# Three heads instead of four between scores and the product with V, and the probabilities brought back on ScalarE's queue

### What does this kernel compute?

```python
def _L1_cond_ref(x, timestep_embed, ada_w, ada_b, qkv_w, qkv_b, out_w, out_b, ffn_w1, ffn_b1, ffn_w2, ffn_b2):
    ...
    ada = (timestep_embed @ ada_w + ada_b)[:, None, :]
    shift1, scale1, gate1, shift2, scale2, gate2 = jnp.split(ada, 6, axis=-1)
    x1 = _ln(x) * (1.0 + scale1) + shift1
    qkv = (x1 @ qkv_w + qkv_b).reshape(Bc, Tc, 3, H, DH)
    q, k, v = (qkv[:, :, 0], qkv[:, :, 1], qkv[:, :, 2])
    attn = jnp.einsum('bthd,bshd->bhts', q, k) * scale
    attn = jax.nn.softmax(attn, axis=-1)
    attn_out = jnp.einsum('bhts,bshd->bthd', attn, v).reshape(Bc, Tc, INNER)
    attn_out = attn_out @ out_w + out_b
    x = x + gate1 * attn_out
    x2 = _ln(x) * (1.0 + scale2) + shift2
    h = jax.nn.gelu(x2 @ ffn_w1 + ffn_b1, approximate=False)
    x = x + gate2 * (h @ ffn_w2 + ffn_b2)
    return x
x = x + _L0_cond_ref(x, 1, ...)      # x plus a layer norm of x and a small attended row
x = x + _L1_cond_ref(x, cond_2048, ...)
return x
```

### What does the change do?

LAG goes from 4 to 3: D(n - 3) is computed in step n. In a clump, the scores now come after the first tile of Y, and D comes last, behind Y and V; the X transposes of the next batch stand between V's tiles instead of Y's. `bring_back`, with the same waits, moves from SyncE to ScalarE: for head n it stands behind ScalarE's last exponential of head n + 1, or behind Q(n + 2) if step n + 1 is a clump. The pieces of layer norm and of weight splitting that hang on these tiles move with them.

```diff
--- before.py
+++ after.py
@@ -31,7 +31,7 @@
 PAIRS = ((HI, HI), (HI, LO), (LO, HI))
 SLOTS = B * HG
 NH = G * SLOTS
-LAG = 4
+LAG = 3
 SLOTS_D = 3
 
 
@@ -67,22 +67,23 @@
     steps = x(0, 0)
     for n in range(HG):
         steps += [("K", n), ("Q", n)]
-        steps += v(0) + v(1) if n == 0 else v(n + 1) if n < HG - 1 else x(0, 1)
+        steps += v(0) + v(1) if n == 0 else v(n + 1) if n < HG - 1 else x(0, 1) + d(0)
         steps += s(n)
     for n in range(HG, NH):
         g, b, h = head(n)
         steps += [("K", n), ("Q", n)]
         if n in (NH - 4, NH - 3):
             steps += x(1, 0, 2 * (n - NH + 4), 2 * (n - NH + 4) + 2)
-        steps += d(n - LAG) + s(n)
-        if clump(n):
+        if not clump(n):
+            steps += d(n - LAG) + s(n)
+        else:
             y, vv = clump_tiles(n)
+            steps += y[:1] + s(n) + y[1:]
             if g == 0 and b < B - 1:
-                steps += vv + y[:2] + x(0, b + 1, 0, 2) + y[2:3] + x(0, b + 1, 2, 4) + y[3:]
-            elif n < NH - 1:
-                steps += vv + y
+                steps += vv[:2] + x(0, b + 1, 0, 2) + vv[2:3] + x(0, b + 1, 2, 4) + vv[3:]
             else:
-                steps += y + vv + d(n - LAG + 1)
+                steps += vv
+            steps += d(n - LAG)
 
     def hh(u, j0=0, j1=4):
         return [("H", u, j) for j in range(j0, j1)]
@@ -91,7 +92,7 @@
         return [("Z", u, i) for i in range(i0, i1)]
 
     steps += hh(0, 0, 2) + d(NH - 3) + hh(0, 2, 4) + d(NH - 2) + x(1, 1) + z(0, 0, 2) + d(NH - 1) + z(0, 2, 4)
-    steps += hh(1) + x(1, 2) + [("Y", G - 1, B - 1, i) for i in range(TT)]
+    steps += hh(1) + [("Y", G - 1, B - 1, i) for i in range(TT)] + x(1, 2)
     steps += z(1, 0, 2) + hh(2) + z(1, 2, 4) + x(1, 3) + z(2) + hh(3)
     for u in range(3, B * JG):
         steps += (hh(u + 1) if u + 1 < B * JG else []) + z(u)
@@ -130,12 +131,17 @@
 
 ACT_EXTRA, DVE_EXTRA = {}, {}
 for _n in range(NH):
+    if _n + 2 < NH:
+        put(ACT_EXTRA, ("Q", _n + 2) if clump(_n + 1) else ("S", _n + 1, TT - 1), ("back", _n))
+    else:
+        put(ACT_EXTRA, ("H", 0, 2 * (_n - NH) + 5), ("back", _n))
     put(ACT_EXTRA, ("Q", LAG - 1) if _n == 0 else ("O", _n - 1), *[("cut", _n, j) for j in range(TT)])
-    _next = clump_tiles(_n)[1][:2] if clump(_n) else (("K", _n + 1), ("Q", _n + 1))
+    _next = clump_tiles(_n)[0][1:3] if clump(_n) else (("K", _n + 1), ("Q", _n + 1))
     put(DVE_EXTRA, ("S", _n, 2), ("inv", _n, 0))
     put(DVE_EXTRA, ("S", _n, 3), ("inv", _n, 1), ("inv", _n, 2))
     put(DVE_EXTRA, _next[0], ("inv", _n, 3), ("turn", _n, 0))
-    put(DVE_EXTRA, _next[1], ("turn", _n, 1), ("turn", _n, 2), ("turn", _n, 3))
+    put(DVE_EXTRA, clump_tiles(_n)[1][1] if _n in (7, 11) else _next[1],
+        ("turn", _n, 1), ("turn", _n, 2), ("turn", _n, 3))
 
 
 def put_stage0(b, sums, affs, hats):
@@ -149,11 +155,11 @@
 for _b in (2, 3):
     _n = HG * _b
     _y, _v = clump_tiles(_n - 1)
-    put_stage0(_b, [("O", _n - 8)] * 2 + [("O", _n - 7)] * 2, [("O", _n - 6), ("O", _n - 5), _v[0], _v[1]],
-               [_v[2], _v[2], _v[3], _v[3]])
+    put_stage0(_b, [("O", _n - 7)] * 2 + [("O", _n - 6)] * 2, [("O", _n - 5), ("S", _n - 1, 3), _y[1], _y[1]],
+               [_y[3], _y[3], _v[0], _v[0]])
 RES_AT = [clump_tiles(NH - 9)[0], clump_tiles(NH - 5)[0], [("Z", 0, i) for i in range(TT)],
           [("Y", G - 1, B - 1, i) for i in range(TT)]]
-HAT1_AT = [[("O", NH - 10)] * 2 + [("O", NH - 9)] * 2, [("V", G - 1, B - 1, i) for i in range(TT)],
+HAT1_AT = [[("O", NH - 9)] * TT, [("V", G - 1, B - 1, i) for i in range(TT)],
            [("H", 1, i) for i in range(TT)], [("H", 2, i) for i in range(TT)]]
 for _b in range(B):
     for _i in range(TT):
@@ -425,15 +431,6 @@
                     sp.dma_start(p_mid[n % SLOTS_D, :, :, q, :].rearrange("s k e -> k s e"),
                                  prob[SQ * q:SQ * q + SQ, n % 2].rearrange("p (s e) -> p s e", s=S // SQ)).then_inc(p_stored[n % 2], 16)
 
-            def bring_back(n):
-
-                sp.wait_ge(p_stored[n % 2], 16 * TT * (n // 2 + 1))
-                for j in range(TT):
-                    if n:
-                        sp.wait_ge(c_lo, TT * (n - 1) + j + 1)
-                    sp.dma_start(rawT[:, j, :], p_mid[n % SLOTS_D, TT * j:TT * j + TT].rearrange("s k q e -> (s k) (q e)")) \
-                        .then_inc(p_loaded[j], 16)
-
             sp.dma_start(cond_sb, cond).then_inc(small_loaded, 16)
             sp.dma_start(bias_rows[0:48, :], qkv_b.rearrange("(r c) -> r c", c=P)).then_inc(small_loaded, 16)
             sp.dma_start(bias_rows[48:64, :], ffn_b1.rearrange("(r c) -> r c", c=P)).then_inc(small_loaded, 16)
@@ -539,14 +536,10 @@
                 if n == NH - 5:
                     sp.wait_ge(xx_stored, 16)
                     load_x_back(1)
-                if n > 1:
-                    bring_back(n - 2)
                 others(n)
             send_out(NH - 1)
-            bring_back(NH - 2)
             sp.wait_ge(res_done, TT * 2)
             load_gate(3, 2)
-            bring_back(NH - 1)
             sp.wait_ge(raw_free, R_MLP + 2)
             load_x_back(2)
             sp.wait_ge(c_lo, TT * NH)
@@ -725,7 +718,7 @@
                 if m == 7 and g:
                     split_pieces(MO, MO, 4 * g + 3, range(3, 4))
                 for t in range(TT):
-                    if n >= LAG - 1:
+                    if n >= LAG - 1 and not clump(n):
                         low_part(n - LAG + 1, t)
                 for t in range(TT):
                     if m == 15 and g < G - 1 and t < 2:
@@ -764,14 +757,17 @@
                 if n == NH - 1:
                     used("Q", n)
                     split_pieces(MQ, FFN_AT[0][0], R_MLP)
-            for n in range(NH - LAG + 1, NH):
-                if n == NH - 3:
+                if clump(n):
+                    for t in range(TT):
+                        low_part(n - LAG + 1, t)
+                if n == NH - 1:
                     used("V", G - 1, B - 1, TT - 1)
                     split_pieces(MO, FFN_AT[0][1], R_MLP + 1, range(2))
+            for n in range(NH - LAG + 1, NH):
                 for j in range(TT):
                     low_part(n, j)
-                if n < NH - 1:
-                    split_pieces(MO, FFN_AT[0][1], R_MLP + 1, range(n - NH + 5, n - NH + 6))
+                if n == NH - 2:
+                    split_pieces(MO, FFN_AT[0][1], R_MLP + 1, range(2, 4))
             for b in (2, 3):
                 inverse_std(2 * B + b)
                 add_xx(b)
@@ -806,6 +802,15 @@
                     nc.scalar.copy(dst, bank).then_inc(hi_done, 1)
                 else:
                     nc.scalar.activation(dst, bank, ACT.Identity, bias=bias).then_inc(hi_done, 1)
+
+            def bring_back(n):
+
+                act.wait_ge(p_stored[n % 2], 16 * TT * (n // 2 + 1))
+                for j in range(TT):
+                    if n:
+                        act.wait_ge(c_lo, TT * (n - 1) + j + 1)
+                    act.dma_start(rawT[:, j, :], p_mid[n % SLOTS_D, TT * j:TT * j + TT].rearrange("s k q e -> (s k) (q e)")) \
+                        .then_inc(p_loaded[j], 16)
 
             mods = [0]
 
@@ -848,6 +853,8 @@
                         act.wait_ge(p_stored[n % 2], 16 * TT * (n // 2))
                     nc.scalar.activation(prob_tile(n, t), by_block(ps_s[:, t, :]), ACT.Exp, bias=neg_max[:, t:t + 1],
                                          accum_out=row_sum[:, t:t + 1]).then_inc(exp_done, 1)
+                elif kind == "back":
+                    bring_back(n)
                 elif kind == "cut":
                     j = tile[2]
                     act.wait_ge(p_loaded[j], 16 * (n + 1))
```

### Where does the old version spend its time?

How to read it: one execution, slowest core, us unless ns; L and a number is a source line. 1 busy time by engine, 2 the same in 40 slices (tenths; PEclk the granted TensorE clock), 3 DMA queues, 4 the chain that set the end, 5 groups by cost and what they waited for, 6 DMA issues and landing times.

```text
span 1558.9 us, 17900 instructions
## 1 busy us (share of the span) xinstructions
PE 1480.8 (95%) x6414; PEld 1194.6 (77%) x6414; DVE 900.3 (58%) x1573; ACT 567.1 (36%) x1166; POOL 771.1 (49%) x803
## 2 busy tenths in 40 slices
PE   4798989879999999999999999999988999999998
PEld 2277777768888888888888888888877778888886
DVE  5678767554654646556464564678655754333355
ACT  1035535343543635436353353533633221111110
POOL 3846737257754638748354873854754314222000
PEclk9899999999999999999999999999998999999999
DMA  9347828295945748667484584957577476223343
GB/s 330 138 132 186 253 65 259 69 292 172 248 127 145 200 108 259 175 176 196 103 231 147 161 248 140 240 140 217 137 248 196 148 220 240 101 94 130 108 128 102
DMA packets 217993, 273.32 MB, mean 175 GB/s; under 512 B 12320, under 2 KB 143456, under 8 KB 214824
## 3 DMA queue, kind: packets, MB, share of 16 engines
q1 hardware_dynamic: 217904, 272.17, 59.8%
HBM read 175.60 MB, written 96.53 MB: 175 GB/s over the span
## 4 chain that ended last, share of the span: by engine, by line
PE 78%; DVE 9%; DMA 4%; POOL 3%; SPq 3%; ACT 3%; issue 1%; DVEq 0%; POOLq 0%; ACTq 0%
PE ps_m L1163 57%; PE ps_s L1163 18%; SPq L425 2%; POOL probT L712 1%; ACT prob L849 1%; DMA raw<-in_L_cond_ffn_w 1%; DMA rawT<-p_mid 1%; DVE prob L1052 1%; PE ps_m L1171 1%; DVE stats L937 1%; DVE raw L885 1%; SPq L434 1%; DVE raw L961 1%; DVE acc L964 1%; POOL W L645 0%
## 5 line engine op out<-in xcount | busy, mean ns | idle before, releaser
L712 POOL TENSOR_TENSOR probT<-rawT,probT 128x512 fp32r<-128x512 f32 x256 | 323.8, 1296 | 333.7 <-ACT probT L856 333.5
L1163 PE MATMUL ps_m<-xT,W 128*128 128x512 f32 x1536 | 360.0, 390 | 0.4 <-DVE xT L999 0.3
L1163 PEld LDWEIGHTS ps_m<-xT,W 128*128 128x128 f32 x1536 | 288.6, 188 | 61.2 <-DVE xT L999 1.5
L1163 PE MATMUL ps_m<-probT,V 128*128 128x512 f32 x768 | 190.5, 397 | 15.3 <-POOL probT L712 15.3
L707 POOL TENSOR_SCALAR prob<-prob,row_inv 128x512 f32<-128x512 f32 x256 | 173.4, 693 | 40.5 <-DVE row_inv L1047 39.9
L1163 PE MATMUL ps_s<-QK 128*128 128x512 f32 x768 | 187.5, 392 | 4.5 <-DVE QK L1001 4.5
L849 ACT ACTIVATE prob<-ps_s,neg_max 128x512 f32<-128x512 f32 x256 | 172.6, 688 | 45.5 <-DVE neg_max L1042 45.5
L808 ACT ACTIVATE QK<-ps_m,cols 128x512 fp32r<-128x512 f32 x128 | 87.7, 692 | 275.4 <-PE ps_m L1163 275.4
L1001 DVE SCALAR_TENSOR_TENSOR QK<-ps_m,cols,QK 128x512 fp32r<-128x512 f32 x128 | 95.8, 748 | 159.1 <-ACT QK L808 159.0
L1163 PEld LDWEIGHTS ps_m<-probT,V 128*128 128x128 f32 x768 | 145.7, 191 | 49.4 <-issue 15.1
L1163 PE MATMUL ps_m<-W,O 128*128 128x512 f32 x768 | 181.9, 396 | 0.2 <-DVE V L999 0.2
(11 more groups left out here) (135 smaller groups left out, 1340.4 us busy)
## 6 DMA issues: line engine op xcount, KB each, us to landing
p_mid<-prob SPq DMA_DIRECT2D x256, 256.0 KB, 4.8
rawT<-p_mid SPq DMA_DIRECT2D x256, 256.0 KB, 4.3
xT<-xT_mid SPq DMA_DIRECT2D x96, 512.0 KB, 5.6
xT_mid<-xT SPq DMA_DIRECT2D x8, 2048.0 KB, 9.9
raw<-in_L_cond_qkv_w SPq DMA_DIRECT2D x12, 1024.0 KB, 6.4
raw<-in_L_cond_ffn_w SPq DMA_DIRECT2D x8, 1024.0 KB, 9.0
acc<-in_x SPq DMA_DIRECT2D x4, 1024.0 KB, 8.0
ada_raw<-in_L_cond_ada_w SPq DMA_DIRECT2D x4, 1024.0 KB, 10.9
```

What stands on the lines that cost most here:

```text
L712: nc.gpsimd.tensor_tensor(probT[:, LO, j, :], rawT[:, j, :], f(probT[:, HI, j, :]), ALU.subtract).then_inc(c_lo, 1)
L1163: last = mm(out_ap, stationary(a, k), moving(c, k), start=(k == 0 and n == 0), stop=(k == last_k - 1 and n == len(PAIRS) - 1))
```

### How long did it take before?

| what | value |
|---|---|
| median of the runs | 1560.98 us (1556.52 to 1561.06) |
| profiled execution, its own time | 1560.6 us |
| its span | 1558.9 us |
| TensorE matmul busy | 1480.8 us (95%) |
| ScalarE, VectorE, GpSimd busy | 567.1, 900.3, 771.1 us |
| TensorE busy from 350 to 1066 us of the span (most of the attention) | 716.00 of 716.00 us |
| TensorE busy from 130 to 350 us (first group of heads) | 197.41 of 220.00 us |
| TensorE busy from 1066 to 1184 us (end of the attention) | 111.61 of 118.00 us |
| TensorE busy from 1184 to 1260 us (first tiles of the MLP) | 67.84 of 76.00 us |
| mean granted TensorE clock in these four stretches | 1.00, 0.94, 0.97, 0.91 |

### What happened to the run time?

Run time went up by 8.3%.

The changed kernel takes 1689.53 us (median; 1684.96 to 1693.82), the kernel before 1561.02 us beside it: a ratio of 1.083, 95% interval 1.0814 to 1.0847, 128.5 us slower. The span of the profiled execution went from 1558.9 to 1691.0 us.

What follows compares the result with a forecast made beforehand. TensorE was taken to bound the kernel, busy without a gap from 350 to 1066 us. Gains of 10 and 8 us, together 18, less 5 for ScalarE, net 13: 1561 - 13 = 1548 us, range 1533 to 1580.

Steps and rivals of the forecast that it cites:

- the gains: At the two ends of the attention: about 10 of 15.4 us and 8 of 15.3 us freed, together 18 us.
- the two later transposes of the normalised x: First group of heads: moved away from their waits for the normalised x, freeing about 10 of 15.4 us.
- the low parts of the probabilities: First group and end of attention: eight TensorE waits, 15.3 us in all, of which 8 us were expected back.
- the first, which was to stay: First group of heads: first of three TensorE waits for the normalised x (15.4 us in all), expected to remain.
- the price of the waiting load on ScalarE: Middle: load between last exponential and K's copy waits for the store and low parts; 5 us taken.
- mostly fits: Middle: two copies of 0.69 us end between 528.9 and 530.2, just ahead of the scores at 530.33.
- the 5 us: Middle: allowance for heads where ScalarE's load and copies do not fit ahead of the scores.
- the sum for one head: Middle: landing at 526.2 to 527.5, issues 1.3 us, two 0.69 us copies, ending 528.9 to 530.2.
- The issues: ScalarE's load of a head: four issues at the shortest 0.319 us add 1.3 us.
- The landing: Store of the same head: lands 2.8 to 4.4 us behind its last issue, at 526.2 to 527.5 us.
- A slack of 0.1 to 1.4 us: Middle: copies end between 528.9 and 530.2, scores start at 530.33; said to mostly fit.
- The strongest case for slower: Median 1.04 us issues on ScalarE: scores 1 to 3 us late, some 30 times; about 1585 us; slower 0.28.

### Why was the prediction wrong?

**The cause.** The changed kernel is 128.5 us slower (1689.5 against 1561.0 us), and the main cause, shown by 90 of these microseconds, is that the load of the probabilities stands in ScalarE's strict order ahead of the copies of K and Q, and has to wait there until the store of the same head has landed. TensorE then waits for K and Q before the scores of about half of the heads: 68.0 us in 64 places (mostly two for a head) against 4.5 us before. Behind these waits the matmuls themselves ran longer in part, at a lower clock: TensorE's busy time rose by 46.8 us. Another 27.2 us are waits of the first tile of Y in three steps, which the same late copies lengthen. With the same load on the same queue placed only behind the next copies of K and Q, the kernel took 1599.5 us, 90 us less, and the waits for QK 9.9 us. With the load at its place but without the wait for the store (it then reads rows of the output weights, not the probabilities) it took 1624.2 us, 65 us less. With the loads on SyncE's queue it took 1607.5 us, 82 us less.

**What was foreseen.** The prediction named the right place: ScalarE's load after the last exponential, waiting for the store, with K's and Q's copies behind it and the scores as the deadline. It also had the gains about right. It expected 10 us back at the two later transposes of the normalised x, and 8 us at the low parts of the probabilities; the waits fell by 6.6 us (15.4 to 8.8) and 8.3 us (15.3 to 7.0). The two later transposes gave back 7.9 us, and the first, which was to stay, waited 1.4 us longer.

**The step that failed.** The failed step is the price of the waiting load on ScalarE. The prediction put the end of Q's copy at 1.4 to 0.1 us ahead of the scores, said that it "mostly fits", and took 5 us for the heads that miss. The gains were 14.9 us and the kernel still 128.5 us slower, so over 140 us were lost, 90 of them by the place of this load alone. Five things were wrong with the 5 us; the first three belong to the sum for one head.

- The copies are not the deadline. The scores also need VectorE's low parts of K and Q, for which the sum had nothing. In the changed kernel the scores began when K's low part was done (646.54 us) and stopped again until Q's was (647.85). That is 1.5 us after the end of Q's copy (646.34), because VectorE also does K's low part, a reciprocal and a transpose first. This is the largest miss of the sum.
- The issues. It counted the shortest one, 0.319 us, four times: 1.3 us. The four took 2.00 us.
- The landing. It took 2.8 to 4.4 us, the minimum and the median of a stretch, and its latest 527.5 us fits a last issue at about 523.1. But the issues of one store do not land alike. In the kernel before, the first of this store landed after 2.8 us, and the last one, started at 522.4, after 6.0 us. In the changed kernel the last issue started at 638.09 and landed after 4.9 us, at 643.0, where the load began. That is 8.35 us after the start of the scores' weight loads (643.02 - 634.67), of which 0.5 us is the store's own later start; the prediction had 6.7 to 8.1 us (526.2 to 527.5, less 519.45). So this term missed by 0.3 us at its upper end.
- The feedback. A slack of 0.1 to 1.4 us was judged as if each head stood for itself. But VectorE makes three of the four transposes of the probabilities only behind Q's low part, so a late copy makes the next store late, and with it the next load. In the first head shown the store began 1.25 us after the scores' first matmul (634.89 to 636.14), in the next 3.09 us after it (646.60 to 649.69), with the same landing of 4.9 us; and the scores waited 0.66 us (and 0.58 for the low part) in one head and 1.53 us (and 0.58) in the next. Behind the step that also holds Y and V the waits are gone for a head or two, and then they come back.
- What hangs on a stalled TensorE. Its clock fell to the lower level after some of these waits (0.59 granted over 1.6 us; ten score matmuls in 4.14 instead of 2.57 us), and the busy time rose by 46.8 us with no matmul added. The estimate of the cost had no term for it. With the loads on SyncE's queue the busy time was 1494.5 us, 33.1 us lower than with the change; so most of the clock's loss goes with the stalls.

The last issue of that store in the kernel before:

```profile
L425 SPq DMA_DIRECT2D p_mid<-prob x1: 1432/1432/1432, 522.4 to 522.4; - x1
...
DMA to landing us min/median/max: 6.0/6.0/6.0
```

**The other side.** The strongest case for slower was 1585 us: waits of 1 to 3 us in two heads of four, some 30 times. Thirty waits of 1 to 3 us are 30 to 90 us, not the 30 to 60 it had, so its own case reached up to about 1633 us. It blamed the length of the issues; but with the issues left where they are and the wait for the store gone, 65 of the 128.5 us went. It also took the wait at the store for settled by the same estimate of the landing, and left out VectorE's low parts, the clock and what else hangs on K's late copy.

**A cost that the prediction did not have.** In three of the steps that also hold Y and V (the clumps) the first tile of Y now comes ahead of the scores, before GpSimd has split the last piece of the output weights: 27.2 us of waits. Splitting them earlier took 13.7 us off the changed kernel, and 14.4 us off the one with the loads on SyncE's queue (1607.5 to 1593.1 us). That part belongs to the new order of the clumps; it was 18.8 us with the loads on SyncE and 27.2 us with the change, which fits the rows: there K's late low part also delays the reciprocal and so GpSimd's normalisation ahead of the split.

**Is three heads too few?** No, in the middle: with the loads on SyncE's queue and the weights early, TensorE waited between 356 and 1020 us only 0.58 and 0.31 us for anything. But that kernel still takes 1593.1 us, 32 us more than before. Its rows show three early waits for QK (13.63, 6.89 and 6.54 us; at the longest the store's four issues stood behind SyncE's other transfers and took 11.00 us, and its load came after them) and 15.8 us for VectorE's additions of Y (4 places), of which the two longest stand behind the residual of the last group, where VectorE waited 12.26 and 12.65 us for x from DRAM. The kernel before has such a slow store too (10.53 us from 319.85), and its TensorE waited 6.66 us for the low parts there; so it is not shown that three heads cost nothing at these early places. No run took these apart, so how the last 32 us split between the experiment's own order on SyncE and the change's order stays open. The kernel with the later load and the earlier weights together was not tried.

The Trainium skill, "DMA: Bandwidth & Descriptors", section "Issuing engines are not separate DMA queues", says that issuing from several engines only saves the sequencer the time of the issues. The runs agree that the transfers gain nothing: with all else as in the changed kernel, the loads landed after a median of 3.9 us from ScalarE and 3.1 us from SyncE.

### What carries over to other kernels?

A transfer that must wait for a semaphore belongs on a queue behind which nothing urgent stands; if it goes on a compute engine, put it behind the copies that TensorE needs next, and at a point where its semaphore has fired by the rows. When a slack is about a microsecond, follow the work to the engine that waits, with every step between (here VectorE's low parts), take the landing of the last transfer of a burst and not of the first, and ask whether a miss feeds back into the next round; if it does, a small miss repeats in every round. A tuned kernel in which TensorE never stops for 700 us has two prices for a stall: the wait itself and the clock after it.

### What did the runs show of the hardware?

TensorE's clock fell behind some waits of 1.5 to 2 us: after 1.53 and 0.58 us of waiting the granted clock was 0.59 over the next 1.6 us, and ten matmuls took 4.14 us instead of 2.57. In other heads with waits of the same size it stayed up (after 1.66 and 0.58 us the ten took 2.57 us), so the loss cannot be read from one wait's length alone. The four transfers of one store do not land after the same time: the first landed after 2.8 and 2.9 us, the last after 6.0 and 4.9 us (kernel before and changed kernel, one store each). A DMA issue on ScalarE starts while the engine still computes: the issues at 589.10 began 0.06 us after the start of Q's copy, which took 0.69 us, so the issue's time is hidden in part when a copy stands just ahead of it.
